# Issuing sixteen input loads from two engines instead of one in an audio-tower kernel

**Trace summary.** How to read it: one execution, slowest core, us unless ns; L and a number is a source line. 1 busy time by engine, 2 the same in 40 slices (tenths; PEclk the granted TensorE clock), 3 DMA queues, 4 the chain that set the end, 5 groups by cost and what they waited for, 6 DMA issues and landing times.

```text
span 57.1 us, 1536 instructions; the slowest of 8 cores (56.1 to 57.1 us)
## 1 busy us (share of the span) xinstructions
PE 49.7 (87%) x534; PEld 34.3 (60%) x534; DVE 39.8 (70%) x140; ACT 32.9 (58%) x90; POOL 21.6 (38%) x30
## 2 busy tenths in 40 slices
PE   4999999849999999999999999999999999902700
PEld 2444265236956879976878887865887757401300
DVE  1042060673980999999999989979819788979830
ACT  4400466143798455999679999568990965043000
POOL 5920001634080000003999998358086300450000
PEclk9999999999999999999999999999999999999955
DMA  0687999999920000000000000000000000220022
GB/s 0 174 70 255 292 345 340 307 245 298 367 100 0 11 0 0 0 0 11 0 11 0 0 0 0 0 11 0 0 0 0 0 11 0 92 92 0 0 92 92
DMA packets 2786, 4.59 MB, mean 80 GB/s; under 512 B 443, under 2 KB 988, under 8 KB 2780
## 3 DMA queue, kind: packets, MB, share of 16 engines
q1 hardware_dynamic: 2780, 4.51, 26.3%
HBM read 3.99 MB, written 0.52 MB: 79 GB/s over the span
## 4 chain that ended last, share of the span: by engine, by line
PE 84%; DVE 7%; issue 2%; ACT 1%; DVEq 0%; ACTq 0%
PE ps L628 13%; PE ps L653 8%; PE ps L603 8%; PE ps L664 8%; PE ps L639 7%; PE ps L675 7%; PE ps L696 7%; PE ps L555 6%; PE ps L562 5%; PE ps L687 4%; PE ps L619 2%; PE ps L703 2%; PE ps L597 2%; PE ps L611 2%; DVE xsT L439 2%
## 5 line engine op out<-in xcount | busy, mean ns | idle before, releaser
L268 POOL TENSOR_TENSOR pr<-e,pr 128x504 f32<-128x504 f32 x8 | 10.1, 1270 | 13.3 <-ACT e L407 12.2
L478 DVE MAX8 top<-ps 128x8 f32<-128x63 f32 x64 | 9.1, 216 | 0.5 <-PE ps L653 0.5
L439 DVE TENSOR_REDUCE xsT<-X 128x128 f32<-128x512 f32 x5 | 5.1, 1017 | 4.8 <-DMA X<-in_x 4.8
L628 PE MATMUL ps<-hnT,wqk 128*128 128x128 f32 x64 | 8.1, 278 | 0.0
L628 PEld LDWEIGHTS ps<-hnT,wqk 128*128 128x128 f32 x64 | 7.7, 192 | 0.7 <-issue 0.6
L391 ACT ACTIVATE k<-ps,bk_par,cst 128x128 f32<-128x128 f32 x16 | 6.5, 464 | 1.1 <-PE ps L628 1.1
L603 PE MATMUL ps<-wtok,xsT 128*128 128x256 f32 x16 | 5.6, 433 | 0.9 <-DVE xsT L439 0.9
L308 POOL TENSOR_TENSOR X<-X 128x256 f32<-128x256 f32 x3 | 2.2, 725 | 10.0 <-DMA X<-in_x 10.0
L461 DVE BATCH_NORM_STATS2 st<-ps 128x6 f32<-128x256 f32 x4 | 1.7, 426 | 5.2 <-PE ps L603 5.2
L653 PE MATMUL ps<-k,q 32*64 32x128 f32 x128 | 5.3, 280 | 0.0
L486 DVE TENSOR_TENSOR e<-ps,top 128x504 f32<-128x504 f32 x8 | 5.3, 672 | 0.0
(11 more groups left out here) (65 smaller groups left out, 80.3 us busy)
## 6 DMA issues: line engine op xcount, KB each, us to landing
X<-in_x SPq DMA_DIRECT2D x8, 256.0 KB, 6.6
wqk<-in_w_qk SPq DMA_DIRECT2D x1, 512.0 KB, 6.9
out<-y SPq DMA_DIRECT2D x4, 128.0 KB, 1.7
wtok<-in_w_tok SPq DMA_DIRECT2D x1, 256.0 KB, 4.8
wv<-in_w_v SPq DMA_DIRECT2D x1, 256.0 KB, 7.6
wo<-in_w_out SPq DMA_DIRECT2D x1, 256.0 KB, 8.9
bias_rows<-in_rows SPq DMA_DIRECT2D x1, 256.0 KB, 8.9
tern_i<-in_w_ffn SPq DMA_DIRECT2D x1, 256.0 KB, 8.8
```

The source lines that it names most:

```text
L268: eng.tensor_tensor(keys(pr, t, i), keys(e, t, i), keys(pr, t, i), ALU.mult).then_inc(p_done[i][t], 1)
L439: nc.vector.tensor_reduce(xsT[:, t, c, :], X[:, t, c, :].rearrange("p (f n) -> p n f", f=POOL), AX.X, ALU.add).then_inc(xs_done[c][t], 1)
L478: last = nc.vector.max(out=top8[:, t, i, r * (HPP // RPP) + g, :], in_=keys_in_psum(t, i)[:, r, g, :])
L628: last = nc.tensor.matmul(chunks_in_psum("qk", t, c)[:, o, :], wqk[:, ci, at:at + P], hnT[:, t, ci, :], start=(ci == 0), stop=(ci == CH - 1))
```

**Starting point.**

| what | us |
|---|---|
| time, median of 2 runs | 59.61 (59.57 to 59.65) |
| time of the profiled execution | 59.52 |
| span of its slowest core | 57.1 |
| spans of the eight cores | 56.1 to 57.1 |
| TensorE busy in that span | 49.7 |
| VectorE busy | 39.8 |
| ScalarE busy | 32.9 |
| GpSimd busy | 21.6 |
| bytes moved, and mean rate | 4.59 MB, 80 GB/s |

**Reference program.**

```python
out = sums_of_4_frames(x) / counts                 # 250 frames -> 63 tokens
h = concat([out, fourier_features(pos)]) @ W.T + b # token projection
n = layernorm(h)                                   # attention, 16 heads of 16 channels
q, k, v = split(n @ w_qkv + b_qkv)
scores = q @ k.T * scale                           # of each row only the top 6 of 63 are kept
h = h + softmax(masked(scores)) @ v @ w_out + b_out
n = layernorm(h)                                   # ternary layer on quantised activations
x_dq = clip(round(n / act_scale), -127, 127) * act_scale
h = h + x_dq @ (ternary_weight - 1).T + ffn_bias
```

**Patch.** The sixteen loads are divided over two lists. SyncE issues eight of them. ScalarE issues the other eight, ahead of the load of its table. The function that issues a load moves out of SyncE's block and takes the issuing engine as an argument; sources, tiles and semaphores stay as they were.

```diff
-LOADS = "x00 pos wtok x01 cst x10 x11 wqk x20 x21 wv x30 x31 wo rows tern".split()
+SYNC_LOADS = "x00 wtok x10 wqk x21 wv x31 rows".split()
+ACT_LOADS = "pos x01 cst x11 x20 x30 wo tern".split()
...
+        def load(queue, name):
+            if name[0] == "x":
+                t, c = int(name[1]), int(name[2])
+                queue.dma_start(X[:, t, c, :], x[t, :, c, :]).then_inc(x_in[c][t], 16)
+                return
...
+            queue.dma_start(tile, source).then_inc(signal, 16)
...
         @block.sync
         def _(sp):
...
-            for name in LOADS:
-                load(name)
+            for name in SYNC_LOADS:
+                load(sp, name)
...
         @block.scalar
         def _(act):
+            for name in ACT_LOADS:
+                load(act, name)
             nc.scalar.preload_act_table_set("natural_log_exp_and_others")
```

More of the change, by code:

```diff
@@ L269, in keep_top @@
                               ALU.mult).then_inc(p_done[i][t], 1)
+        def load(queue, name):
[3 more added lines that the diff above has]
+                return
+            tile, source, signal = {
+                "pos": (pos[:, :], w_pos, pos_in), "cst": (cst[:, :], consts, consts_in),
+                "rows": (bias_rows[:, :, :], rows.unsqueeze(0).broadcast_to([P, 2, D]), rows_in), "wtok": (wtok[:, :, :], w_tok, tok_w_in),
+                "wqk": (wqk[:, :, :], w_qk, qk_w_in), "wv": (wv[:, :, :], w_v, v_w_in),
+                "wo": (wo[:, :, :], w_out, out_w_in), "tern": (tern_i[:, :, :], w_ffn, ffn_w_in)}[name]
+            queue.dma_start(tile, source).then_inc(signal, 16)
         block = ctx.enter_context(nc.Block())
```

**After the run.** New time over old: 1.0316, so slower.

The changed kernel takes 61.62 us (median of 12 runs, 61.0 to 63.44) against 59.55 us (10 runs, 58.84 to 59.89): a ratio of 1.0316, 95% interval 1.0265 to 1.0367. It is slower by 3.2%. The medians lie 2.07 us apart, the ratio makes 1.9 us. The spans of the eight cores, 56.1 to 57.1 us before, are now 57.4 to 59.3 us.

What follows compares the result with a forecast made beforehand. The prediction took TensorE's chain, not the loads, to bound the first 14 us. Earlier loads gain 0 and ScalarE's added issues cost 0: 59.6 + 0 - 0 = 59.6 us, range 58.9 to 61.2.

Steps and rivals of the forecast that it cites:

- the strongest way to a slower kernel: ScalarE's issues stretch to 0.8 us, table ready at 9.2, TensorE idles 1.8 us: 61.4 us; over 2% slower: chance 0.22.
- TensorE, not a load, sets the end in the first 14 us; slack of about 1.5 us.: First 14 us: TensorE's chain of waits holds no DMA; x01's sum has about 1.5 us slack before its token product.
- Frames land 1 to 2 us earlier, into the slack, worth 0.: With two issuers x01 is issued at about 1.3 instead of 2.11 us; earlier landing falls into slack, worth 0.
- Eight issues of 0.43 us, table load at 4.3 us.: ScalarE's issues move its table load from 0.80 to about 4.3 us, ending at 5.6; hidden behind fillings until 8.24.

**Why the prediction was wrong.**

The prediction was 59.6 us with a range of 58.9 to 61.2; the kernel took 61.62 us, outside it and slower.

**The main cause of the measured outcome** is the late landing of what the second tile needs. ScalarE's new queue had the constants, 4.5 KB in rows of 36 bytes, ahead of x11, the second half of the second tile. On the mean of the cores ScalarE first used the constants at 9.2 instead of 7.9 us and x11 was summed at 12.1 instead of 10.0 us, and the query and key products began 1.2 us later. Core 2 shows it without any fall of the clock; first the kernel before, then the changed one:

```profile
9.55 0.72 POOL L308 TENSOR_TENSOR X<-X 128x256 f32<-128x256 f32 x1 [6.39 <-DMA X<-in_x]
...
13.14 0.60 PE L603 MATMUL ps<-wtok,xsT 128*128 128x256 f32 x2
...
13.87 2.02 PE L628 MATMUL ps<-hnT,wqk 128*128 128x128 f32 x16
```

```profile
12.87 0.73 POOL L309 TENSOR_TENSOR X<-X 128x256 f32<-128x256 f32 x1 [9.71 <-DMA X<-in_x]
...
14.27 0.67 PE L606 MATMUL ps<-wtok,xsT 128*128 128x256 f32 x2 [0.58 <-POOL xsT L311]
...
14.99 1.95 PE L631 MATMUL ps<-hnT,wqk 128*128 128x128 f32 x16
```

The sum begins 3.3 us later, the fourth token product 1.1 us, and the core's span grew from 57.1 to 58.6 us.

With four loads on ScalarE, so that its table load is early again, but the constants still in its queue, the kernel took 61.24 us; with the constants moved to SyncE's queue as well it took 59.52 us, a ratio of 0.9993 to the kernel before (0.9960 to 1.0026). No run of the one (61.04 us and more) was as fast as any of the other (60.34 us and less). So by the medians 1.7 us hang on the queue in which these 4.5 KB lie. The ScalarE queue moved the same 0.58 MB in both runs, in 476 and in 332 packets. The Trainium skill, "DMA: Bandwidth & Descriptors", section "Queues, rings and completion order", says that each transfer engine takes turns between the queues that have work for it and moves a whole packet from one before it switches. If the small rows use up their queue's turns while the other queue moves large ones, the delay of x11 follows. That is an inference from the rule: the two runs don't contradict it, but no run here counted turns, and x11 was also issued 0.44 us earlier once the constants had left. So how so few bytes delay x11 by 3.2 us is not shown.

**The second cause**, nearly as large, is ScalarE's lateness, which the prediction named as the strongest way to a slower kernel. When only the constants and the bias rows changed queues, x11 was early (8.7 us) and never waited for, but ScalarE still issued eight loads, and the kernel took 60.78 us. Holding only the table load of the kernel before, to 5.81 us and to 6.67 us, gave 59.74 and 60.83 us. The costs don't add up: either alone makes 1.2 to 1.7 us, and the two together 2.07 us, as they delay the same products. The two differ by core: the latest query and key products of the changed kernel (core 1, 15.35 us) came after the latest table load (6.78 us) and without any wait for x11.

Step by step:

- *TensorE, not a load, sets the end in the first 14 us; slack of about 1.5 us.* Right for the kernel before. With only the position tile, x01 and x11 issued by ScalarE both costs were gone and x01 was still issued early; that brought 59.52 us, no gain, as the slack foretold: the latest core began its query and key products at 13.93 us, against 13.96 before.
- *Frames land 1 to 2 us earlier, into the slack, worth 0.* This is the step that failed. It looked at x01 alone (the second half of the first tile) and reckoned from the time of issue, which moved by less than 1 us. VectorE's sum of x01 began 0.4 us earlier on the mean of the cores, on the slowest core at 8.47 instead of 7.39 us; and x11 and the constants, which the sum left out, were first used later by 2.1 and 1.4 us. For x11 the slack before was 2.3 us on the slowest core (summed by 10.81 us, its product at 13.14 us), and there it came 3.3 us later. The transfers had been the limit from about 5 us on before, 329 GB/s at a DMA share of 1.00 between 5 and 10 us, so earlier issues could only change who gets the bandwidth. The Trainium skill, the same page, "Rules for kernel authors", says that spreading loads over issuing engines saves only issue time. The trace agrees as to the rate: the fastest slice of the slowest core moved 391 GB/s after the change and 386 before.
- *Eight issues of 0.43 us, table load at 4.3 us.* The term was too small. Late issues took 0.78 to 0.84 us on the slowest core, and the table load started at 4.8 to 6.8 us. So ScalarE's copy was not hidden everywhere: TensorE waited for it before the first token product on four cores, up to 1.85 us.
- *The way to a slower kernel, 61.4 us: long issues and a late table load.* Its mechanism is real, but that its number is close is partly luck: it put the table at 9.2 us ready, and the latest was ready at 8.1 us (6.78 + 1.28), and without the late x11 and constants this way cost 1.2 to 1.3 us.
- *Nothing was said of TensorE's clock.* On the slowest core the granted clock was 0.58 and 0.57 between 14 and 18 us, and sixteen query and key products took 3.02 instead of 1.94 us, so 1.1 of the 2.2 us by which the longest span grew is clock. Windows of that core (stretch, its length, busy us of PE, PEld, DVE, ACT, POOL, then granted clock, DMA share, GB/s):

```profile
12.00:14.00 2.00, 1.36 (x6) 0.67 (x6) 0.54 (x1) 1.18 (x5) 1.36 (x3) 1.00 0.82 309
14.00:16.00 2.00, 2.00 (x8) 1.62 (x9) 1.03 (x3) 0.49 (x3) 0.95 (x2) 0.58 1.02 377
16.00:18.00 2.00, 2.00 (x13) 2.00 (x12) 1.89 (x3) 1.15 (x4) 1.19 (x2) 0.57 0.32 123
```

Before the fall TensorE had stood 1.85 us ahead of the first token product and 1.06 us ahead of the third. Over all executions that list spans and clocks of the cores, a core's mean clock was below 0.94 in 23 of 104 cases after the change, and such cores took a mean of 59.08 us against 57.67 for the others; in 21 executions of the kernel before it was 2 of 168 cases. A second form of the same loss doesn't show in the granted clock: on core 1 of the changed kernel TensorE waited 0.70 us for its first token product, and the products after it took nearly twice their later time until 13.6 us, at a granted clock of 1.00:

```profile
11.66 1.91 PE L565 MATMUL ps<-const-bfloat16-1.0 128*128 128x512 bf16 x4
```

  Before, the same four filling products took 1.03 us on every core. With the table load alone held to 6.67 us this slow stretch, in one form or the other, decides the price: a core that waited 2.70 us and kept the full rate ended at 57.0 us, one that waited 0.58 us and didn't ended at 58.8 us. So the waits cost twice on some cores: once as waits, and once through TensorE's rate. That the waits cause the slow stretch is inferred from the order of events and from its return in the runs with either cost alone; no run here held the clock fixed.

**What to carry to other kernels.**

When transfers already run at their limit, a second issuing queue needn't make data land earlier; it redistributes the landings, and here a load of 128 rows of 36 bytes, ahead of a needed tile in the second queue, went with 1.7 us. Work out, for every tile that somebody waits for, what lands ahead of it in its own queue and how much slack it has, and not only when it is issued. And an engine that has early work of its own should get few issues: on the slowest core late ones took about 0.8 us against 0.37 to 0.63 us at first, and what the slack allows is small (a table load at 5.81 us was nearly free here by the medians, one at 6.67 us cost 1.2 us). Look at every core and at TensorE's rate after a wait: the wait's own length told little of its price.

**What the runs showed of the hardware that was not expected.**

- An issue isn't a fixed price: ScalarE's took 0.37 to 0.63 us at the start and 0.78 to 0.84 us at the end of its list.
- The first tile's first half, alone at the head of SyncE's queue, was summed between 3.4 and 4.3 us before, and between 4.0 and 6.5 us with two queues; with three loads on ScalarE (the position tile, x01 and x11) it was still 4.0 to 6.5 us and cost nothing.
- TensorE's early products run at two rates that the granted clock doesn't show. The four filling products took 1.89 us on one core of the kernel before and 1.04 us on the slowest core of the changed one, both in slices with a granted clock of 1.00:

```profile
6.35 1.89 PE L562 MATMUL ps<-const-bfloat16-1.0 128*128 128x512 bf16 x4
```

```profile
5.31 1.04 PE L565 MATMUL ps<-const-bfloat16-1.0 128*128 128x512 bf16 x4
```

  Before, three cores (2, 4 and 6) were at the slow rate until about 10 us, and all three had spans of 57.1 us, the longest. In the profile of the changed kernel it was cores 1, 2, 3 and 7, and on core 1 the slow rate lasted until 13.6 us.
